# The rotary embedding's swap of neighbours by transfers between partition halves, issued by ScalarE, in place of VectorE's shuffle

**Trace summary.** The page is one execution under the profiler, slowest core; times in us unless marked ns, Lnnn a source line. Parts: engine busy times, 40 slices in busy tenths (PEclk is TensorE's granted clock), DMA queues, the critical chain, the costliest instruction groups (busy, mean ns, idle before and its releaser), DMA issues. The chain is left out here.

```text
span 1064.5 us, 21405 instructions
## 1 busy us (share of the span) xinstructions
PE 943.8 (89%) x7722; PEld 386.7 (36%) x7722; DVE 884.4 (83%) x1215; ACT 721.0 (68%) x1574; POOL 392.2 (37%) x499
## 2 busy tenths in 40 slices
PE   3777743699999999999999999999999899999798
PEld 1443331223243333334333433343434232332365
DVE  6888866989989998898888888878898799875854
ACT  3445420088878878887888788868887788799532
POOL 4777837656510132222222222232211444355200
PEclk9888875589999999999999999999999999999899
DMA  9565533030110035325422443245424321121022
GB/s 327 179 218 205 199 120 101 19 92 2 51 51 2 2 88 149 93 72 154 141 94 73 147 144 97 71 145 136 109 56 121 99 61 41 37 66 55 21 77 82
DMA packets 81791, 106.38 MB, mean 100 GB/s; under 512 B 10008, under 2 KB 58775, under 8 KB 80663
## 3 DMA queue, kind: packets, MB, share of 16 engines
q1 hardware_dynamic: 75158, 87.18, 26.1%
q0 software_dynamic: 6528, 17.83, 6.2%
HBM read 67.13 MB, written 37.49 MB: 98 GB/s over the span
## 5 line engine op out<-in xcount | busy, mean ns | idle before, releaser
L1234 DVE TENSOR_REDUCE blk<-psP 128x2 f32<-128x1024 f32 (+2 forms) x576 | 639.1, 1161 | 85.5 <-PE psP L1404 45.8
L1178 ACT ACTIVATE probs<-psS 128x512 f32<-128x512 f32 (+3 forms) x1280 | 588.0, 540 | 178.4 <-PE psS L1442 172.9
L1442 PE MATMUL psS<-Qs,Ks 50*128 50x512 f16 (+3 forms) x1280 | 321.3, 353 | 9.5 <-ACT probs L1178 6.5
L1401 PE MATMUL psP<-Ks,Qs 48*128 48x512 f16 (+3 forms) x1280 | 284.5, 364 | 38.0 <-DVE blk L1234 21.1
L1492 PE MATMUL psO<-probs,Vs 128*32 128x512 f32 (+3 forms) x2560 | 300.4, 544 | 3.0 <-POOL probs L1094 2.0
L1094 POOL TENSOR_SCALAR_AFFINE_SELECT probs<-probs 128x512 f32<-128x512 f32 x128 | 82.5, 645 | 318.5 <-ACT probs L1178 316.9
L1442 PEld LDWEIGHTS psS<-Qs,Ks 50*128 50x128 f16 x1280 | 92.8, 94 | 234.7 <-ACT probs L1178 150.6
L1401 PEld LDWEIGHTS psP<-Ks,Qs 48*128 48x128 f16 x1280 | 75.4, 95 | 154.3 <-DVE blk L1234 110.8
L1117 POOL DMA_INDIRECT xn<-norm_scratch,ids x72 | 68.4, 951 | 130.1 <-PE psP L1456 118.1
L1404 PE MATMUL psP<-later,eye 64*128 64x128 bf16 x1024 | 90.9, 223 | 0.0
L692 PE MATMUL psQ<-xp,wqp 128*128 128x512 f16 x192 | 58.5, 461 | 28.1 <-DVE rot L531 23.5
(11 more groups left out here) (175 smaller groups left out, 710.3 us busy)
## 6 DMA issues: line engine op xcount, KB each, us to landing
xn<-we_scratch SPq DMA_DIRECT2D x72, 256.0 KB
expert_scratch<-xn SPq DMA_DIRECT2D x36, 256.0 KB, 2.1
v_scratch<-vst SPq DMA_DIRECT2D x8, 1024.0 KB, 4.0
qk_scratch<-part SPq DMA_DIRECT2D x32, 256.0 KB, 2.9
Vs<-v_scratch SPq DMA_DIRECT2D x16, 512.0 KB, 4.4
Ks<-qk_scratch SPq DMA_DIRECT2D x96, 64.0 KB
Qs<-qk_scratch SPq DMA_DIRECT2D x96, 64.0 KB, 2.2
acc<-x SPq DMA_DIRECT2D x8, 512.0 KB, 9.3
```

Source lines behind the costliest of these rows:

```text
L1178: nc.scalar.activation(probs[u % NPR][:, h, q0:CH], psS[:, n % SB, q0:CH], ACT.Exp, scale=exp_scale).then_inc(s_read[n % SB], 1)
L1234: nc.vector.tensor_reduce(out, src, AX.X, ALU.max).then_inc(item_ok[slot], 1)
L1401: ins = pe.matmul(psP[:, slot, at:at + w], Qs[r][rows, qt // CT, p, t * P:(t + 1) * P], Ks[r][rows, kc, p, 0:w], start=True, stop=True)
L1442: pe.matmul(psS[:, n % SB, q0:CH], Ks[r][rows, kt // CT, p, kt % CT * P:(kt % CT + 1) * P], Qs[r][rows, c, p, q0:CH], start=True, stop=Tru ...
```

**Starting point.**

| | us |
|---|---|
| median of 3 executions | 1067.89 |
| lowest to highest | 1067.37 to 1070.14 |
| profiled execution, its own time | 1066.27 |
| its span in the trace | 1064.5 |
| busy: TensorE, VectorE, ScalarE, GpSimd | 943.8, 884.4, 721.0, 392.2 |

**Reference program.**

```python
xn = _layernorm(x)                       # x: (2, 2048, 256)
q, k, v = split(xn @ Wqkv)               # 16 heads of 16
Q, K = _rope(Q), _rope(K)                # x*cos + rotate_half(x)*sin
...
def _rotate_half(x):
    xr = x.reshape(*x.shape[:-1], -1, 2)
    x1, x2 = (xr[..., 0], xr[..., 1])
    return jnp.stack((-x2, x1), axis=-1).reshape(x.shape)
...
attn = softmax(causal(Q @ K.T * scale)) @ V
return x + (attn @ Wout + bout) + mixture_of_experts(xn)   # top 2 of 10 gates, 8 experts
```

**Modification.** The features of a tile are laid out anew (by the order of the weights' columns and of the cosine and sine tables), so that the two members of a pair are 64 partitions apart. A new function `swap` on ScalarE copies a tile of `psQ` to a buffer `qs` in SBUF, waits for that copy and for GpSimd's last use of `swp`, and issues two transfers that write the two halves of `qs` to the other halves of `swp`. VectorE's shuffle is gone, and its product with the cosines waits for ScalarE's copy (`qs_ok`); GpSimd waits for the transfers (`swp_in`) ahead of its product and for VectorE ahead of its sum. Stores and loads of `qk_scratch` follow the new layout, with the same sizes.

```diff
--- before.py
+++ after.py
@@ -105,6 +105,7 @@
         less = [sb(f"less{i}", [P, CT]) for i in range(2)]
         vst = [sb(f"vst{i}", [P, CT, HEADS, VW]) for i in range(2)]
         rot = [sb(f"rot{i}", [P, CH]) for i in range(QKT)]
+        qs = [sb(f"qs{i}", [P, CH]) for i in range(QKT)]
         swp = [sb(f"swp{i}", [P, CH]) for i in range(QKT)]
         part = [sb(f"part{i}", [P, NP, CH], F16) for i in range(QKT)]
 
@@ -160,6 +161,8 @@
         v_stored = pair("v_stored")
         qk_ps = sem("qk_ps")
         rope_ok = each("rope_ok")
+        qs_ok = each("qs_ok")
+        swp_in = [ctx.enter_context(nc.semaphore(f"swp_in{k}")) for k in range(QKT)]
         sum_ok = each("sum_ok")
         high_ok = each("high_ok")
         split_ok = each("split_ok")
@@ -231,8 +234,7 @@
                              vst[b][:, :, :, :].rearrange("p t h w -> p (t h w)")).then_inc(v_stored[b], 16)
                 for k in range(QKT):
                     sp.wait_ge(split_ok[k], ONE + s + 1)
-                    g = b * (HEADS // HG) + k % 2 * (P // GR)
-                    sp.dma_start(qk_s[k // 2, :, j, g:g + P // GR, :, :, :].rearrange("p g d h n -> (g d h) p n"),
+                    sp.dma_start(qk_s[k // 2, :, j, b * (D // P) + k % 2, :, :, :, :].rearrange("p d i h n -> (d i h) p n"),
                                  part[k][:, :, :]).then_inc(part_stored[k], 16)
 
             for j in range(CHUNKS):
@@ -338,12 +340,13 @@
                     s = 2 * j + b
                     for k in range(QKT):
 
-                        pool.wait_ge(rope_ok[k], ONE + s + 1)
+                        pool.wait_ge(swp_in[k], 32 * (s + 1))
                         pool.sem_inc(pool_carrier, 1)
                         nc.gpsimd.tensor_tensor(swp[k][:, :], swp[k][:, :],
                                                 trig[:, 1:2, bass.ds(j * CH, CH)].rearrange("p o n -> p (o n)"), ALU.mult
                                                 ).then_inc(pool_step, 1)
                         pool.wait_ge(pool_step, ONE + done + QKT * s + k + 1)
+                        pool.wait_ge(rope_ok[k], ONE + s + 1)
                         nc.gpsimd.tensor_tensor(rot[k][:, :], rot[k][:, :], swp[k][:, :], ALU.add
                                                 ).then_inc(sum_ok[k], 1)
 
@@ -380,6 +383,18 @@
                     ins = nc.scalar.activation(xn[:, tile, :], acc[:, tile, :], ACT.Identity, bias=less[b][:, t:t + 1],
                                                scale=rstd[b][:, t:t + 1])
                 ins.then_inc(xn_ok, 1)
+
+            def swap(s, k):
+
+                act.wait_ge(qk_ps, ONE + QKT * s + k + 1)
+                if s > 0:
+                    act.wait_ge(swp_in[k], 32 * s)
+                nc.scalar.copy(qs[k][:, :], psQ[:, k % 2, :]).then_inc(qs_ok[k], 1)
+                act.wait_ge(qs_ok[k], ONE + s + 1)
+                act.wait_ge(sum_ok[k], ONE + s)
+                half = [slice(i * P // 2, (i + 1) * P // 2) for i in range(2)]
+                for i in range(2):
+                    act.dma_start(swp[k][half[i], :], qs[k][half[1 - i], :]).then_inc(swp_in[k], 16)
 
             def high(s, k):
                 act.wait_ge(sum_ok[k], ONE + s + 1)
@@ -418,9 +433,14 @@
                     first, more = start and b == 0, not (last and b == 1)
                     if not first:
                         high(s - 1, 2)
+                    swap(s, 0)
+                    if not first:
                         high(s - 1, 3)
+                    swap(s, 1)
                     if more:
                         high_x(s + 1, 1 - b)
+                    swap(s, 2)
+                    swap(s, 3)
                     high(s, 0)
                     if not last:
                         deviation(s + 2, b)
@@ -520,14 +540,11 @@
                 dve.wait_ge(wm_ps, ONE + 2)
                 scales(WE - 5, slice(OF_E, OF_E + 1), psV[:, 3:4, 0:P])
 
-            SWAP = [i ^ HG for i in range(32)]
-
             def rope(s, j, k):
-                dve.wait_ge(qk_ps, ONE + QKT * s + k + 1)
+                dve.wait_ge(qs_ok[k], ONE + s + 1)
 
                 dve.wait_ge(split_ok[k], ONE + s)
                 dve.sem_inc(carrier, 1)
-                nc.vector.stream_shuffle(swp[k][:, :], psQ[:, k % 2, :], SWAP)
                 nc.vector.tensor_tensor(rot[k][:, :], psQ[:, k % 2, :],
                                         trig[:, 0:1, bass.ds(j * CH, CH)].rearrange("p o n -> p (o n)"), ALU.mult
                                         ).then_inc(rope_ok[k], 1)
@@ -986,12 +1003,12 @@
                 for a in range(SIDES):
                     at, hs = a * ROW0, slice(a * PAIRS, (a + 1) * PAIRS)
                     sp.dma_start(Qs[r][at:at + HD, cs, :, :].rearrange("r c q n -> r c (q n)"),
-                                 qk_s[0, 0, cs, g, :, hs, :].rearrange("c d q n -> d c (q n)")
+                                 qk_s[0, 0, cs, g // 2, :, g % 2, hs, :].rearrange("c d q n -> d c (q n)")
                                  ).then_inc(q_in[r][half], 16)
                     for p in range(NP):
                         to = at + (p + 1) * HD
                         sp.dma_start(Qs[r][to:to + HD, cs, :, :].rearrange("r c q n -> r c (q n)"),
-                                     qk_s[0, p, cs, g, :, hs, :].rearrange("c d q n -> d c (q n)")
+                                     qk_s[0, p, cs, g // 2, :, g % 2, hs, :].rearrange("c d q n -> d c (q n)")
                                      ).then_inc(q_in[r][half], 16)
 
             def load_k(g, r, half):
@@ -1001,10 +1018,10 @@
                     for p in range(NP):
                         to = at + p * HD
                         sp.dma_start(Ks[r][to:to + HD, cs, :, :].rearrange("r c q n -> r c (q n)"),
-                                     qk_s[1, p, cs, g, :, hs, :].rearrange("c d q n -> d c (q n)")
+                                     qk_s[1, p, cs, g // 2, :, g % 2, hs, :].rearrange("c d q n -> d c (q n)")
                                      ).then_inc(k_in[r][half], 16)
                     sp.dma_start(Ks[r][at + 2 * HD:at + PR, cs, :, :].rearrange("r c q n -> r c (q n)"),
-                                 qk_s[1, 0, cs, g, :, hs, :].rearrange("c d q n -> d c (q n)")
+                                 qk_s[1, 0, cs, g // 2, :, g % 2, hs, :].rearrange("c d q n -> d c (q n)")
                                  ).then_inc(k_in[r][half], 16)
 
             def load_v(g, r, half):
@@ -1616,7 +1633,7 @@
 
 def build(nc, x, wqk, wvg, wout, bout, gb, we, be, cos, sin, out):
 
-    qk_s = nc.dram_tensor("qk_scratch", [2, NP, CHUNKS, GROUPS, HD, HG, CH], F16, kind="Internal").ap()
+    qk_s = nc.dram_tensor("qk_scratch", [2, NP, CHUNKS, GROUPS * GR // P, HD, P // GR, HG, CH], F16, kind="Internal").ap()
     v_s = nc.dram_tensor("v_scratch", [B, P, TT, HEADS * VW], F32, kind="Internal").ap()
     we_s = nc.dram_tensor("we_scratch", [EXPERTS, P, 2 * KC * D], F16, kind="Internal").ap()
     xd = nc.dram_tensor("norm_scratch", [TILES * P, D], F32, kind="Internal").ap()
@@ -1675,8 +1692,8 @@
 def rotary_tables():
 
     inv = (1.0 / np.float32(10000.0) ** (np.arange(0, HD, 2, dtype=np.float32) / np.float32(HD))).astype(np.float32)
-    f = np.arange(N, dtype=np.float32)[None, :] * np.tile(np.repeat(np.repeat(inv, 2), HG), P // GR)[:, None]
-    sign = np.where(np.arange(P) // HG % 2 == 0, -1.0, 1.0).astype(np.float32)[:, None]
+    f = np.arange(N, dtype=np.float32)[None, :] * np.tile(np.repeat(inv, P // HD), 2)[:, None]
+    sign = np.where(np.arange(P) < P // 2, -1.0, 1.0).astype(np.float32)[:, None]
 
     back = np.float32(QSCALE / XSCALE)
     return np.cos(f).astype(np.float32) * back, (np.sin(f) * sign).astype(np.float32) * back
@@ -1691,7 +1708,7 @@
     cos, sin = rotary_tables()
     arrays = {
         "x": np.ascontiguousarray(L0_attn_X),
-        "wqk": np.ascontiguousarray(wqkv[:, :2 * D].reshape(D, 2 * D // GR, HG, HD).transpose(0, 1, 3, 2).reshape(D, 2 * D)),
+        "wqk": np.ascontiguousarray(wqkv[:, :2 * D].reshape(D, 2 * D // P, P // GR, HG, HD // 2, 2).transpose(0, 1, 5, 4, 2, 3).reshape(D, 2 * D)),
         "wvg": np.ascontiguousarray(np.concatenate([wqkv[:, 2 * D:], np.asarray(L0_ffn_gate_w).T], axis=1)),
         "wout": np.ascontiguousarray(L0_attn_Wout),
         "bout": np.asarray(L0_attn_bout).reshape(1, D),
```

**After the run.** Run time went up by 1.4%.

The changed kernel is slower: the median of six executions is 1081.85 us (1080.73 to 1083.68), that of the kernel before on the same occasions 1067.22 us. The ratio is 1.0135, 95% interval 1.0121 to 1.0150, about 14.6 us.

The account below looks back on a forecast made before the run. The prediction took a chain across ScalarE and VectorE, with no engine full, to set the projection step. It added 5 us over eight steps and 2 us for the first to 1067.9, giving 1075 us, range 1064 to 1088.

Parts of the forecast that it names:

- The reading of the stage before: Projection steps of 14.4 us: no engine fills them; a chain across ScalarE and VectorE sets the period.
- The price of the issues: ScalarE's queue: copy of about 0.6 us and two issues, 1.3 us a tile, 5.3 us a step.
- The latency on the first tile: Start of a projection step: `swp` lands near 104.2, so GpSimd starts 1.2 us later than at 102.99.
- The period: Projection steps: 14.7 to 15.5 us each, so 2 to 9 us more over eight steps.
- the 5 us in the sum: Projection stage: the loss taken for eight steps, out of an estimated 2 to 9 us.
- The first step: First projection step: 2 us more, as its transfers meet the initial loads.
- That the attention gives nothing back: Attention after the projections: starts later by the same amount, 7 us, and recovers none of it.
- The way to the other side: Projections: VectorE's lost 2.9 us and earlier `psQ` release cut the period to 13.6, giving 1061.5 us; chance of faster 0.17.

**Why the prediction was right, and where a size was off.**

The forecast was 1075 us with a range of 1064 to 1088, slower; measured were 1081.85 us, a ratio of 1.0135 (1.0121 to 1.0150). The direction and the cause that it named, the exchange's work in ScalarE's queue and its latency, were borne out. The forecast rise was 7 us and the measured one 14.6, twice that: several terms were too small, and it is the width of the range that holds the measured time.

**Main cause.** The exchange on ScalarE's queue lengthened two loops of the projection stage, each of which alone holds most steps of 512 rows at 14.4 to 15.4 us. The first is ScalarE's own queue: four copies of 0.58 us and four pairs of issues of 1.12 us or more. With all of it in place but nobody waiting for the data (GpSimd multiplied ScalarE's copy, so the rotation used the wrong partner), the kernel still took 1.0058 (1.0036 to 1.0081) of the time before. The second runs through the data: GpSimd's first two tiles, ScalarE's cast, value copy, layer norm, weight split, cast and copy, then issue and landing (3.8 us of 14.4). With the issues moved to SyncE and the data waited for, the kernel took 1.0091 (1.0069 to 1.0114). With both loops opened and the same 64 transfers still running it took 0.9942 (0.9922 to 0.9963), the same as without any transfer, 0.9949 (0.9929 to 0.9968). From there to the changed kernel (1.0135) is 1.9% of the time, of which 0.6% is a gain over the kernel before that the changed kernel did not keep. The changed kernel has both loops at once and is slower than either alone: from the third step's start to the eighth's its steps averaged 15.69 us, against 14.47 with nobody waiting for the data, 14.86 with SyncE issuing, 12.51 with both loops opened and 13.97 before. In the step from 104.47 to 120.48 us ScalarE's queue took 16.01 us, where it took 14.84 with nobody waiting; of these 1.2 us, 0.4 are a longer pair of issues (2.00 for 1.64 us) and most of the others waits for TensorE's tile (0.28) and GpSimd's sum (0.37). That the second loop causes these waits was not tested by itself.

**The reading of the stage before** was that no engine is full and that a chain through ScalarE and VectorE sets the period. This held. VectorE fell from 26.7 to 20.3 busy us in 30 and the kernel became slower.

**The price of the issues** was mis-sized. Two issues were put at 0.72 us, from the 0.36 us of SyncE's stores; they took 1.12 us, up to 2.1 for one of them. With a copy of 0.58 us a tile costs ScalarE 1.7 us, 6.8 a step in place of the 5.3 foreseen. On top of 7.0 us of work that makes 13.8 us, and what is left of the step goes into the third tile's issues, whose pair took 1.6 to 2.6 us in steps 2 to 7, into gaps between instructions, and into waits in a fixed order.

**The latency on the first tile** was right in its sum: GpSimd was to start 1.2 us later in the step than before; it started 4.14 us after ScalarE's first cast against 3.00, 1.1 us later (4.14 to 4.98 us in steps 3 to 7). That two parts offset each other there is luck: the issues took 0.4 us more than foreseen, and the data came 1.9 us after their end, where 2.2 were allowed.

**The period** was foreseen at 14.7 to 15.5 us, and the first six steps took 15.45 in the mean. But the 5 us in the sum stand for steps of about 15.0 against one of 14.4. The first six lost 7.4 us (85.3 to 92.7), and the kernel before needed only 12.40 us for its seventh step (117.26 to 129.66), which has no layer norm of later rows to do, and the changed one 14.90 (124.72 to 139.62): 2.5 us of the loss lie in this one step. It is the wait for the data that costs them: with nobody waiting that step took 12.73 us, with SyncE issuing and the data waited for 14.78. From the first step's start to the eighth's the loss is 9.9 us, where 5 were foreseen over all eight steps, and 2 more for the first.

**The first step** was given 2 us for transfers that meet the initial loads. They do meet them, and landed after 4.4 us in the median there (24 to 36 us) against 2.9 in all, but it delays nothing: GpSimd's first product starts at 32.01 us against 31.95, as it was busy with its own preparation until then. A loss of that size comes a step later, so the 2 us match something by luck: from the first start to the second it took 15.49 us in place of 13.60, with 4.53 us of waiting for the second step's first transfer.

**That the attention gives nothing back** held: the stage ends 10.7 us later (161.9 to 172.6) and the span is 11.5 us longer. What stays open is a rest of about 3 us: the profiled executions differ by 11.8 us (1066.27 and 1078.06), the timed medians by 14.6. The profiled execution of the changed kernel lies 3.8 us below its median, so the trace shows a quick one, and no trace shows where the other 3 us are.

**The way to the other side** was that VectorE's relief and the earlier release of PSUM shorten the period, to 1061.5 us. A gain of this size exists: with both loops opened the kernel took 1060.67 us. Which part of it is VectorE's relief is not shown, as in that run GpSimd's product also stops waiting for VectorE. In the changed kernel the queue and the latency cost more than the gain.

The Trainium skill, "DMA: Bandwidth & Descriptors", section "Issuing engines are not separate DMA queues", says that issuing from more engines saves only the sequencer's time for initiating a DMA, "which is usually small relative to the DMA itself". The traces agree on what it saves: with SyncE issuing in place of ScalarE, the median landing stayed at 2.9 us. They differ on its weight here: two issues of 1.12 us beside a landing of 2.9 us, and taking the transfers off ScalarE's queue when nobody waits for them was worth 1.2% (1.0058 to 0.9942).

The same page, section "Rules for kernel authors", advises one 128-partition transfer in place of two to disjoint halves. The trace agrees: one took 0.47 us to issue, two 1.12, and with one the ratio fell from 1.0135 to 1.0048. But that one transfer copied straight; an exchange of halves in a single transfer was not tried.

**What to carry to other kernels.**

Before work moves from one engine to transfers, add copy and issue time to the queue of the engine that will issue them, since issues do not show as busy, and read the issue time from a trace of transfers of that shape. Then follow the data around the whole loop of a step, through every instruction that stands behind it in order: here opening either loop alone recovered a third to somewhat over half of the loss, and opening both gave all of it and 0.6% more. A step that is shorter than the others before the change, such as the last one, has to be summed by itself.

**What the runs showed of the hardware that was not expected.**

- Issuing a 64-partition transfer of 128 KB took ScalarE 0.58 us in the median and up to 2.1 us; one of 128 partitions and 256 KB took it 0.47 us. The issuing engine mattered little: SyncE took 0.60 us in the median and up to 2.0 for the same halves. In the changed kernel the long ones came mostly for the third tile of a step (a pair took 2.00 us at 111.07), soon after SyncE had issued a store of 512 KB (109.24); that this is the reason was not tested.
- 8.39 MB more through the DMA engines, 0.94 busy in place of 0.65 from 60 to 90 us, left the kernel's time unchanged where nobody waited for them and SyncE issued them (ratios 0.9942 with them and 0.9949 without).
